# The second product of each pair of blocks also as seven half-size products

**Profiler page.** How to read it: one execution, slowest core, us unless ns; L and a number is a source line. 1 busy time by engine, 2 the same in 40 slices (tenths; PEclk the granted TensorE clock), 3 DMA queues, 4 the chain that set the end, 5 groups by cost and what they waited for, 6 DMA issues and landing times.

```text
span 1053.8 us, 14744 instructions; the slowest of 8 cores (1047.8 to 1053.8 us)
## 1 busy us (share of the span) xinstructions
PE 943.8 (90%) x4336; PEld 413.0 (39%) x4336; DVE 741.0 (70%) x1213; ACT 607.8 (58%) x630; POOL 97.1 (9%) x171
## 2 busy tenths in 40 slices
PE   2897174689799999999999999999999999999996
PEld 0232022234344444444444444444444444444442
DVE  2877798959878777786868585858586868676501
ACT  1445888813455447666657575656565666666630
POOL 0221000201000000000000000100101000000000
PEclk9899588799899999999999999999999999999999
DMA  8999597422553444355353535261617171706051
GB/s 251 330 361 327 181 393 265 118 71 65 128 100 84 95 110 81 71 91 110 71 130 61 140 58 143 42 152 36 163 26 175 21 180 21 160 11 140 1 122 42
DMA packets 212983, 135.05 MB, mean 128 GB/s; under 512 B 191776, under 2 KB 191776, under 8 KB 212896
## 3 DMA queue, kind: packets, MB, share of 16 engines
q1 hardware_dynamic: 208416, 117.76, 44.6%
q0 software_dynamic: 4480, 16.25, 4.1%
HBM read 70.03 MB, written 16.25 MB: 82 GB/s over the span
## 4 chain that ended last, share of the span: by engine, by line
PE 75%; SPq 6%; DVE 4%; ACT 4%; DMA 3%; DVEq 2%; issue 2%; ACTq 1%; POOL 1%; POOLq 0%
PE pw L1276 39%; PE pw L1341 21%; PE pw L1232 5%; SPq L253 4%; PE pr L1341 4%; PE pr L1232 3%; ACT BIG L529 2%; ACT BIG L492 2%; DMA BIG<-xh 2%; SPq L243 2%; PE pu L1244 2%; PE pw L1441 1%; DMA BIG<-BIG 1%; ACTq L494 1%; PE py L1254 1%
## 5 line engine op out<-in xcount | busy, mean ns | idle before, releaser
L1276 PE MATMUL pw<-BIG 128*128 128x512 fp8e4 x1920 | 429.2, 383 | 18.6 <-DVE BIG L969 8.5
L1276 PEld LDWEIGHTS pw<-BIG 128*128 128x128 bf16 x1920 | 186.9, 99 | 251.5 <-issue 35.6
L1341 PE MATMUL pw<-BIG 128*128 128x512 fp8e4 x1056 | 240.7, 379 | 2.5 <-DVE BIG L945 1.5
L900 DVE TENSOR_REDUCE sm<-BIG 128x1 f32<-128x1024 f32 x124 | 146.6, 1211 | 14.3 <-ACT BIG L545 10.3
L1341 PEld LDWEIGHTS pw<-BIG 128*128 128x128 f16 x1056 | 102.1, 98 | 129.8 <-issue 8.1
L695 ACT COPY BIG<-pw 128x512 f32<-128x512 f32 x132 | 77.0, 584 | 112.6 <-PE pw L1341 112.5
L634 ACT ACTIVATE BIG<-BIG,sm 128x4096 f16<-128x4096 f32 x28 | 106.2, 3794 | 41.9 <-DVE sm L921 41.9
L699 ACT ACTIVATE BIG<-BIG,sm 128x512 f32<-128x512 f32 x132 | 93.7, 719 | 50.2 <-DVE BIG L1074 50.2
L1074 DVE TENSOR_TENSOR BIG<-pw,BIG 128x512 f32<-128x512 f32 x88 | 60.6, 689 | 79.4 <-ACT BIG L695 50.4
L639 ACT ACTIVATE BIG<-BIG,sm 128x4096 bf16<-128x4096 f16 x28 | 103.8, 3708 | 2.5
L1232 PE MATMUL pw<-BIG 128*128 128x512 fp8e4 x384 | 91.3, 389 | 12.3 <-DVE BIG L969 9.7
(11 more groups left out here) (134 smaller groups left out, 866.0 us busy)
## 6 DMA issues: line engine op xcount, KB each, us to landing
BIG<-w2t SPq DMA_DIRECT2D x9, 2048.0 KB, 16.0
BIG<-xh SPq DMA_DIRECT2D x33, 512.0 KB, 18.3
BIG<-w1t SPq DMA_DIRECT2D x32, 512.0 KB, 17.8
BIG<-xo SPq DMA_DIRECT2D x31, 512.0 KB, 4.7
out<-BIG POOLq DMA_DIRECT2D x30, 512.0 KB, 5.0
BIG<-BIG SPq DMA_TRANSPOSE x90, 3.2
out<-BIG POOLq DMA_DIRECT2D x2, 256.0 KB, 2.3
BIG<-winT SPq DMA_DIRECT2D x1, 256.0 KB, 8.8
```

The costliest lines, as they stand in the source:

```text
L900: v.tensor_reduce(am4[:, 4 * ((c + 1) % 2) + j:4 * ((c + 1) % 2) + j + 1], h_of(c)[:, j * 1024:(j + 1) * 1024], AX.X, ALU.max, apply_absol ...
L1276: i = t.matmul(po[:, d * 512:(d + 1) * 512], k2T_of(c)[:, 4 * w + n % 4, :], t2T[w][:, n % 4, d * 512:(d + 1) * 512], start=(n == 0), stop ...
L1341: m = t.matmul(bank, a[:, k, :], w[:, k, :], start=start and k == 0, stop=k == 3, skip_group_check=not start)
```

**Starting point.**

- time, median of 3 runs: 1055.36 us (1054.8 to 1057.08)
- span of the profiled execution, slowest core: 1053.8 us
- spans of the eight cores: 1047.8 to 1053.8 us
- TensorE matmul busy: 943.8 us (90%), 4336 instructions
- VectorE busy: 741.0 us (70%)
- ScalarE busy: 607.8 us (58%)
- GpSimd busy: 97.1 us (9%)
- share of the chain that ended last: TensorE 75%, SyncE's queue 6%, VectorE 4%, ScalarE 4%
- HBM read, written: 70.03 MB, 16.25 MB

**Reference program.**

```python
def _quant_weight(w):
    s = jnp.clip(jnp.mean(jnp.abs(w)), EPS, None)
    wq = jnp.clip(jnp.round(w / s), -1.0, 1.0) * s
    return w + jax.lax.stop_gradient(wq - w)
def _quant_act(x):
    scale = 127.0 / jnp.clip(jnp.max(jnp.abs(x), axis=-1, keepdims=True), EPS, None)
    xq = jnp.clip(jnp.round(x * scale), -128.0, 127.0) / scale
    return x + jax.lax.stop_gradient(xq - x)
def _bitlinear(x, w):
    return jnp.einsum('bsi,oi->bso', _quant_act(x), _quant_weight(w))
...
x = x + _L0_attn_ref(_layernorm(x, axis=-1), ...)      # x: 4 x 8192 x 1024
h = jax.nn.gelu(_bitlinear(_layernorm(x), w1), approximate=False)   # 1024 -> 4096
x = x + _bitlinear(h, w2)                              # 4096 -> 1024
```

**Modification.** The second product of a pair becomes seven products of half size too (B1 to B7, each 16 matmuls of 512 columns: 112 a pair). The two blocks' transposed h are the left operand; its sums z1 to z4 (128x2048, f16) are formed on GpSimd, in the last pair on VectorE. Four sums of the second weight for each of four groups (`tb2`, and one in place) and the in-place one of the first weight (`wdiff3`) are formed on GpSimd. B1, B6, B7, B4 pile up in one PSUM bank and B5, B3 in another; after each product VectorE adds the bank to a half of x (`gather`, 128x512, seven a pair). To free SBUF, x is written to the output tensor after the state-space layer, its buffer is used for the centred x, and it is read back before the gathers. h is rounded in place, so the four column groups go in the order 2, 3, 0, 1. The order of VectorE's, ScalarE's, GpSimd's and SyncE's lists in the stage of pairs changes with it. Its core:

```diff
@@ -90,9 +91,12 @@
     k1s = [at(56, D, F16), at(58, D, F16)]
     k1T = [at(184 + 2 * i, D, BF16).rearrange("p (k t) -> p k t", k=8) for i in range(2)]
     k1Th = [at(184 + 2 * i, D, F16).rearrange("p (k t) -> p k t", k=8) for i in range(2)]
-    k2h = [at(188, H, F16), at(64, H, F16)]
-    k2b = [at(188, H, BF16), at(64, H, BF16)]
+    k2h = [at(80, H, F16), at(160, H, F16)]
+    k2b = [at(80, H, BF16), at(160, H, BF16)]
+    k2last = at(136, H, F16)
+    k2h0, k2b0 = at(188, H, F16), at(188, H, BF16)
     k2T = [at(o, H, BF16).rearrange("p (m t) -> p m t", m=32) for o in (32, 72)]
+    k2Th = [at(o, H, F16).rearrange("p (m t) -> p m t", m=32) for o in (32, 72, 128)]
 
 
 
...
+
...
+        def bank(q, pos):
+            return (pos + max(q - 1, 0)) % 2
+
+        def k2T_pair(p, own):
+            return k2Th[1], k2Th[2 if p == pairs(own) - 1 else 0]
 
 
...
+                    sp.wait_ge(S["z3"], p)
+                    sp.wait_ge(S["z4"], p)
+                elif p and c == own - 1:
+                    sp.wait_ge(S["M3"], 4 * pairs(own))
+                elif p:
+                    sp.wait_ge(S["B7"], p)
+                    sp.wait_ge(S["B4"], p)
+                    sp.wait_ge(S["z1"], p)
+                sp.dma_start_transpose(out=k2T_pair(p, own)[0 if c % 2 else 1],
+                                       in_=k2last if c == own - 2 else k2h_of(c)).then_inc(S[f"hT{c % 2}"], 16)
 
...
+            def spill(c):
+                sp.wait_ge(S["x2"], c + 1)
+                sp.dma_start(out=out_d[c], in_=x_of(c)).then_inc(S[spilled(c)[0]], 16)
+
+            def reload(c):
+                sem, count = spilled(c)
+                sp.wait_ge(S[sem], count)
+                sp.wait_ge(S[f"od{c % 2}"], 16 * (c // 2))
+                sp.dma_start(out=xg[c % 2], in_=out_d[c]).then_inc(S[f"rl{c % 2}"], 16)
 
...
             for q in range(pairs(own)):
                 c0, c1 = PAIR0 + 2 * q, PAIR0 + 2 * q + 1
+                if q >= 1:
+                    tk2(c1 - 2)
+                    reload(c0 - 2)
+                    reload(c1 - 2)
+                else:
+                    reload(8)
                 load(c0 + 4)
...
-                tk2(c1)
-                load(c1 + 4)
+                if c0 + 4 < own:
+                    txn(c0 + 4)
+            tk2(own - 1)
+            reload(own - 2)
+            reload(own - 1)
+            last = pairs(own)
+            for sem, c, d in (("v2", own - 2, 0), ("v7", own - 1, 1), ("v3", own - 2, 1), ("v4", own - 1, 0)):
+                sp.wait_ge(S[sem], last)
+                sp.dma_start(out=out_d[c, :, d * 512:(d + 1) * 512],
+                             in_=xg[c % 2][:, d * 512:(d + 1) * 512]).then_inc(S["odl"], 16)
+            sp.wait_ge(S["odl"], 64)
 
         @block.sync
...
+            def wsum2(w, i):
+                b11, b12 = t2T[w][:, :, 0:512], t2T[w][:, :, 512:1024]
+                b21, b22 = t2T[w + 4][:, :, 0:512], t2T[w + 4][:, :, 512:1024]
+                if i == 0:
+                    g.tensor_tensor(tb2[w][0], b12, b11, ALU.subtract, saturate=False).then_inc(S["tz"], 1)
+                elif i == 1:
+                    g.wait_ge(S["tz"], 3 * w + 1)
+                    g.tensor_tensor(tb2[w][1], b22, tb2[w][0], ALU.subtract, saturate=False).then_inc(S["tz"], 1)
+                else:
+                    g.wait_ge(S["tz"], 3 * w + 2)
+                    g.tensor_tensor(tb2[w][2], b21, tb2[w][1], ALU.subtract, saturate=False).then_inc(S["tz"], 1)
+
...
+            def wdiff3(j):
+                b12, b22 = t1g[2 * j + 1][:, 0:2048], t1g[2 * j + 1][:, 2048:4096]
+                g.wait_ge(S["mm1"], 8 * (PAIR0 - 1) + 2 * j + 2)
+                g.tensor_tensor(b12, b22, b12, ALU.subtract, saturate=False).then_inc(S["t3"], 1)
+
+            def zsum1(p):
+                c0 = PAIR0 + 2 * p
+                k2a, k2c = k2T_pair(p, own)
+                g.wait_ge(S[f"hT{(c0 + 1) % 2}"], hT_count(c0 + 1))
+                if p:
+                    g.wait_ge(S["B5"], p)
+                g.tensor_tensor(z1T, k2c[:, 0:16, :], k2c[:, 16:32, :], ALU.add).then_inc(S["z1"], 1)
+
+            def zsum2(p):
+                c0 = PAIR0 + 2 * p
+                k2a, k2c = k2T_pair(p, own)
+                g.wait_ge(S[f"hT{c0 % 2}"], hT_count(c0))
+                g.wait_ge(S["z1"], p + 1)
+                if p:
+                    g.wait_ge(S["B6"], p)
+                g.tensor_tensor(z2T, z1T, k2a[:, 0:16, :], ALU.subtract).then_inc(S["z2"], 1)
+
+            def zsum3(p):
+                k2a, k2c = k2T_pair(p, own)
+                g.wait_ge(S["z1"], p + 1)
+                g.tensor_tensor(k2c[:, 0:16, :], k2a[:, 0:16, :], k2c[:, 0:16, :],
+                                ALU.subtract).then_inc(S["z3"], 1)
+
...
-                    inv1(c1 + 2)
+                    inv2_(c1 + 2)
                 if c0 + 4 < own:
                     inv1(c0 + 4)
-                if c0 + 2 < own:
-                    inv2_(c0 + 2)
-                if c1 + 2 < own:
-                    inv2_(c1 + 2)
+                    inv1(c1 + 4)
                 store(c0 - 2)
-            for c in range(own - 3, own - 1):
-                store(c)
-            for d in range(2):
-                g.wait_ge(S["out"], own + d)
-                g.dma_start(out=out_d[own - 1, :, d * 512:(d + 1) * 512],
-                            in_=x_of(own - 1)[:, d * 512:(d + 1) * 512]).then_inc(
-                                S[f"od{(own - 1) % NX}"], 16)
-            for i in range(NX):
-                g.wait_ge(S[f"od{i}"], 16 * (len(range(i, own, NX)) + (i == (own - 1) % NX)))
...
@@ -630,13 +825,12 @@
 
             def k2scaled(c):
                 s.wait_ge(S["hs"], c - 2)
-                s.wait_ge(S[f"hT{c % 2}"], hT_count(c - 2))
-                s.activation(k2h[c % 2], h_of(c), AF.Identity, bias=magic,
+                s.activation(k2h_of(c), h_of(c), AF.Identity, bias=magic,
                              scale=two(sc2, c)).then_inc(S["k2h"], 1)
 
             def k2int(c):
-                s.wait_ge(S["k2h"], c + 1)
-                s.activation(k2b[c % 2], k2h[c % 2], AF.Identity, bias=nmagic,
+                s.wait_ge(S["k2h"], c + 1 if c < own - 2 else c)
+                s.activation(k2b_of(c) if c < PAIR0 else k2h_of(c), k2h_of(c), AF.Identity, bias=nmagic,
                              scale=1.0).then_inc(S["k2"], 1)
 
             def k2round(c):
...
-                    hbf(nxt[1])
                 g12(3)
+                if c0 < own - 2:
+                    k2round(c0)
+                k2round(c1)
                 if c0 + 4 < own:
                     xnorm(c0 + 4)
-                k2round(c0)
-                k2round(c1)
 
         @block.scalar
         def _(s):
...
                 v.tensor_scalar(ve2, mv2[:, 1:2], EPS, None, op0=ALU.add).then_inc(S["ve2"], 1)
-                if c > PAIR0 + 2:
-                    v.wait_ge(S["M4"], 4 * ((c - PAIR0) // 2))
+
+            def requant_b(c):
+                xx, xc = x_of(c), xc_of(c)
+                if c >= PAIR0 + 2:
+                    sem, count = spilled(c)
+                    v.wait_ge(S[sem], count)
                 v.tensor_scalar(xc, xx, mv2[:, 0:1], None, op0=ALU.subtract); D_()
                 v.tensor_reduce(amx, xc, AX.X, ALU.max, apply_absolute_value=True); D_()
+
...
+            def gather(p, product, src, c, d, sem):
+                half = xg[c % 2][:, d * 512:(d + 1) * 512]
+                v.wait_ge(S[product], p + 1)
+                v.wait_ge(S[f"rl{c % 2}"], 16 * (c // 2))
+                v.scalar_tensor_tensor(half, src, a2_of(c), half,
+                                       op0=ALU.mult, op1=ALU.add).then_inc(S[sem], 1)
 
             def absum(w, lo, hi, dst, loaded):
                 v.wait_ge(S[f"w{w}"], loaded)
...
+            def v1(p):
+                gather(p, "B1", pp[chain_bank(p)], PAIR0 + 2 * p, 0, "v1")
+
+            def v5(p):
+                gather(p, "B5", pq[chain_bank(p)], PAIR0 + 2 * p + 1, 1, "v5")
+
...
+                add22(3)
+                hmax(c0, JS[1])
+                hmax(c1, JS[2])
+                add12(3)
+                if more:
+                    addy(nxt[1])
+                hmax(c0, JS[2])
+                hmax(c1, JS[3])
+                if q:
+                    v1(q - 1)
+                hmax(c0, JS[3])
+                hscale(c0, 2)
+                if not more:
+                    D_()
+                    v.tensor_scalar(k2last, h_of(c0), two(sc2, c0), MAGIC, op0=ALU.mult, op1=ALU.add)
+                    D_()
+                    v.tensor_scalar(k2last, k2last, -MAGIC, None, op0=ALU.add).then_inc(S["k2z"], 1)
+                if q:
+                    v5(q - 1)
+                if more:
+                    requant_c(nxt[0])
+                if q:
+                    D_()
+                    v6(q - 1)
+                if more:
+                    requant_a(nxt[1])
+                    requant_b(nxt[1])
+                if q:
```

(261 more changed lines are left out.)

309 lines of the change are left out of this document (203 added, 106 removed).

**Predicted.** The prediction took TensorE to bound the stage of pairs: 1055.4 us, less 38.3 for the matmuls saved, plus 10 of new waiting and 3 for weight sums, spills and the last pair's chain, gives 1030 us, range 1016 to 1050.

**Outcome.** Run time went up by 7.7%.

The changed kernel took 1135.85 us (median of 4 runs, 1134.45 to 1140.35), against 1055.96 us for the kernel before: a ratio of 1.0768, 95% interval 1.0745 to 1.079. It is slower by 80 us, where 26 us less had been forecast.

A forecast was written before the change was run, and what follows sets the result against it.

The forecast's parts named there:

- TensorE sets the pace and 16 matmuls fewer a pair, 3.48 us, lie wholly on the path: Stage of pairs: TensorE busy all 86.00 us; 16 fewer matmuls save 3.48 us a pair, 38.3 us over 11 pairs.
- The clock stays at full: TensorE in the pairs: the removed matmuls are priced at an unchanged full clock, 0.2176 us per 512-column matmul.
- About 0.9 us of new waiting a pair, from the slack of ScalarE's rounding of h and VectorE's sums: Behind each pair's first product: both slacks, 5.17 and about 2 us, shrink to about nothing; 10 us of waiting in all.
- GpSimd's sums hold nothing up below about 9 us each: In each pair: GpSimd, nearly idle, has some 40 us of room for four wide sums, which therefore delay nothing.
- GpSimd's weight sums, the spills and the last pair's chain cost 3 us: Weight sums ahead of the pairs, spills, and the last pair's store, reload and gather: perhaps 3 us more.
- The strongest way to the other side: VectorE's chain, slowed by GpSimd and the transfers, 1074 us: In each pair, VectorE's hscale-to-gathers chain becomes the pace, 4 us more than counted, about 1074 us; slower overall given 0.09.

**Why the prediction was wrong.**

The change made the kernel 7.7% slower (1135.9 us for 1056.0) where 1030 us had been forecast. The main cause, with 46.5 us, is an order: in SyncE's list the reads back of x (x was written out after the state-space layer and comes back for the final additions, into the buffer from which the pair before is stored) stand ahead of the transpose of the next pair's normalized x, and a read back may not be issued until the store of the same buffer has landed, 12.5 us after the store's issue in one pair of the trace. The transpose that TensorE needs came late in nearly every pair (5.6 us of waiting in that pair, with a mean clock of 0.80 behind it). With the reads back issued behind the transpose, and nothing else changed, the kernel took 1089.4 us. Step by step:

- **TensorE sets the pace and 16 matmuls fewer a pair, 3.48 us, lie wholly on the path.** The count was right (4160 matmuls for 4336), and behind the last pair's first product, where nothing is prepared for a next pair, 4.7 us were gained. In the steady state the premise fell: TensorE no longer sets the pace. A pair of 54.4 us became one of 62.2 us.
- **The clock stays at full.** This failed: the mean granted clock over core 7's span fell from 0.960 to 0.923. It follows the waits; with the reads back moved alone, the eight matmuls behind the wait took 1.90 us for 3.59.
- **About 0.9 us of new waiting a pair, from the slack of ScalarE's rounding of h and VectorE's sums.** This is the step that missed most. The two waits it looked at were real but small (in one pair 1.2 us for the sums and 0.5 for a gather). The actual loss was 11.3 us a pair, and the largest part of it, 5.7 us (a pair of 62.2 us became one of 56.5 with the reads back moved), stood in a place it had not looked at: the transpose ahead of the small product `mmu`. In the kernel before ScalarE had finished the block's normalized x 6.4 us before TensorE turned to it (872.97 and 879.39 us on core 3); the change put `mmu` earlier in TensorE's list, which left 3.4 us, and put the read back in front of the transpose in SyncE's. A transpose took 3.2 us from issue to landing in the median before, so its own length was no trouble; its place in SyncE's list wasn't followed. No run put `mmu` back to its old place, so what that step costs by itself stays open.
- **GpSimd's sums hold nothing up below about 9 us each.** Their size was no trouble: 4.05 us each. But they were judged only as a producer, by when their results are ready. While one runs, VectorE's `tensor_scalar` from SBUF and its sums of two SBUF operands wait: the centring of x rose from 0.75 to 1.46 us in the mean. With the sums of h cut to a sixteenth from the second pair on, and nothing else changed, the kernel took 1120.5 us, 15.4 us less, and TensorE's wait for VectorE's additions fell from 22.1 to 3.1 us.
- **GpSimd's weight sums, the spills and the last pair's chain cost 3 us.** This was mis-sized: with the reads back moved, the sums of h narrow and the weight sums narrow as well, the kernel gained 22.9 us more, and the first pair began at 417.7 us in place of 430.1. VectorE was held in the same way: two groups of its own weight sums took 4.7 and 4.0 us each instead of 2.3; up to 4.4 us may instead be ScalarE's wait for GpSimd's small steps. The spills stayed in that run, and with them the start of the pairs was as in the kernel before. The last pair's chain cost no more than a wait of 3.8 us.
- **The strongest way to the other side: VectorE's chain, slowed by GpSimd and the transfers, 1074 us.** It came nearest to what happened. The slowing by GpSimd was named and is there, but as the second cause; the added transfers are there too, since the transpose took 6.25 us to land in one pair, and 4.1 us with the reads back moved behind it. The price of 4 us a pair was far too small (the pair lost 11.3 us, for which 0.9 had been counted), since the order of SyncE's list was not in it.

The three causes found add up: 46.5 + 15.4 (62.5 together) + 22.9 = 85 us, from 1135.9 to 1050.4 us. Only the first is a gain that a finished kernel can have as it is, since the others were found by leaving sums out. What still parts 1050.4 us from the ideal of 1056 - 38 = 1018 us (38 us for the 176 matmuls) fits the 3.0 us by which each pair is still longer than its matmuls, about 33 us in 11 pairs; some 2 us of that are short waits, and this was only read from the trace. How much of the 46.5 us is the transpose's later issue and how much its slower landing behind the reads back wasn't separated; in one pair each was worth about 2 us.

**What to carry to other kernels.**

When a change adds DMAs to a queue that works in order, follow each wait of the queue to what stands behind it: a read back that waits for a store holds every transpose and load listed after it, and the consumer feels the whole chain. Work moved to an idle engine isn't free if it holds up a busy one while it runs: count the busy engine's operations of the kinds that stretch before the idle engine's room. A saving on the pacing engine is a bound only; check for each product the slack between when its input is ready and when it is used, above all for products whose place in the list moves.

**What the runs showed of the hardware that had not been expected.**

- A store of 512 KB issued 1.5 us after a transpose of 128x4096 f16 took 12.46 us to land, where the median of GpSimd's stores in this kernel is 4.8 us.
- A 128x2048 sum on GpSimd took 4.05 us in f16 and 3.8 to 4.4 us in fp8 (means by line; single ones up to 5.7), against 1.23 us (f16) and 2.29 us (fp8) on VectorE. While GpSimd worked, single VectorE operations of 0.75 us took up to 6.77 us, behind two fp8 sums of GpSimd back to back (7.61 us).
- VectorE's sum of two 128x512 f16 operands in SBUF kept its 0.42 us, as no wide sum of GpSimd ran then in the pairs that were read; its fp8 sums of 128x2048 did not (4.71 us in the mean for 2.29).
